# Three small jobs of GpSimd moved to VectorE and TensorE in a fused attention and FP4 feed-forward block

**Profile.** How to read it: one execution, slowest core, us unless ns; L and a number is a source line. 1 busy time by engine, 2 the same in 40 slices (tenths; PEclk the granted TensorE clock), 3 DMA queues, 4 the chain that set the end, 5 groups by cost and what they waited for, 6 DMA issues and landing times.

```text
span 225.5 us, 3677 instructions; the slowest of 8 cores (212.8 to 225.5 us)
## 1 busy us (share of the span) xinstructions
PE 192.7 (85%) x1272; PEld 159.2 (71%) x1272; DVE 165.0 (73%) x364; ACT 113.7 (50%) x225; POOL 128.3 (57%) x183
## 2 busy tenths in 40 slices
PE   0559998839997939998999999888896999999965
PEld 0536865528896627777988888766695888889854
DVE  1668799995778997158287697669795798866782
ACT  3567848917779535346276434532443345244240
POOL 4344566873434881700217288657889988755470
PEclk9999999988885675688888888886886888888889
DMA  6989700000000000000000000000000000000001
GB/s 167 274 279 305 240 7 0 4 0 0 0 3 0 0 3 0 0 1 3 1 3 0 3 0 3 0 0 0 4 0 1 23 26 0 23 23 3 25 23 47
DMA packets 6678, 8.44 MB, mean 37 GB/s; under 512 B 514, under 2 KB 5506, under 8 KB 6660
## 3 DMA queue, kind: packets, MB, share of 16 engines
q1 hardware_dynamic: 6240, 7.67, 11.1%
q10 hardware_dynamic: 420, 0.54, 0.8%
HBM read 7.16 MB, written 1.05 MB: 36 GB/s over the span
## 4 chain that ended last, share of the span: by engine, by line
PE 58%; DVE 18%; POOL 7%; ACT 6%; issue 5%; DMA 5%; SPq 0%; POOLq 0%; ACTq 0%; DVEq 0%
PE banks L967 15%; PE banks L823 6%; PE banks L990 6%; DMA phiT<-x_first 5%; PE banks L876 4%; PE banks L853 4%; PE banks L867 4%; PE banks L940 4%; PE banks L800 3%; PE banks L833 3%; DVE qs L1100 3%; PE banks L899 2%; DVE qa L1103 2%; PE banks L885 2%; DVE sclr L1092 1%
## 5 line engine op out<-in xcount | busy, mean ns | idle before, releaser
L413 POOL TENSOR_SCALAR_AFFINE_SELECT sT<-sT 128x1024 f32<-128x1024 f32 x8 | 9.1, 1135 | 29.9 <-ACT sT L638 29.9
L967 PE MATMUL banks<-guH,f_xqTH 128*128 128x512 f32 (+1 forms) x48 | 21.5, 447 | 0.7 <-DVE f_xqTL L1290 0.7
L967 PE MATMUL banks<-guL,f_xqTH 128*128 128x512 f32 (+1 forms) x48 | 20.6, 429 | 0.0
L967 PE MATMUL banks<-guH,f_xqTL 128*128 128x512 f32 (+1 forms) x48 | 20.5, 426 | 0.0
L990 PE MATMUL banks<-wdH,hTH 128*128 128x256 f32 (+1 forms) x48 | 16.1, 336 | 0.8 <-DVE hTL L1243 0.8
L690 ACT ACTIVATE f_h<-banks 128x704 f32<-128x704 f32 x8 | 6.1, 759 | 20.5 <-PE banks L967 20.5
L467 POOL TENSOR_TENSOR f_hv<-f_h,f_hr 128x704 f32<-128x704 f32 (+2 forms) x10 | 11.5, 1149 | 8.6 <-DVE f_hr L1299 8.6
L1142 DVE SCALAR_TENSOR_TENSOR phiT<-banks,bqk,ex 128x512 f32<-128x512 f32 x8 | 6.0, 751 | 12.4 <-ACT ex L604 12.4
L396 POOL TENSOR_TENSOR guL<-gu_whole,guH 128x512 fp32r<-128x512 f32 (+1 forms) x8 | 9.2, 1157 | 10.2 <-ACT gu_whole L552 10.2
L454 POOL TENSOR_TENSOR f_ha<-f_ha,f_hnsc 128x704 f32<-128x704 f32 (+2 forms) x10 | 11.8, 1183 | 4.9 <-DVE f_ha L1279 4.5
L990 PE MATMUL banks<-wdH,hTL 128*128 128x256 f32 (+1 forms) x48 | 14.4, 300 | 0.0
(11 more groups left out here) (187 smaller groups left out, 659.5 us busy)
## 6 DMA issues: line engine op xcount, KB each, us to landing
phiT<-x_first SPq DMA_DIRECT2D x2, 512.0 KB, 7.4
X<-x_own SPq DMA_DIRECT2D x2, 512.0 KB, 13.9
wmod_sb<-wmod SPq DMA_DIRECT2D x1, 1024.0 KB, 14.4
out<-X SPq DMA_DIRECT2D x8, 128.0 KB, 1.7
raw_d<-w_down SPq DMA_DIRECT2D x1, 704.0 KB, 12.0
raw_gu<-w_gate SPq DMA_DIRECT2D x1, 640.0 KB, 10.3
raw_gu<-w_up SPq DMA_DIRECT2D x1, 640.0 KB, 11.2
wmod_sb<-wmod SPq DMA_DIRECT2D x1, 512.0 KB, 6.5
```

What stands on the lines that cost most here:

```text
L413: nc.gpsimd.affine_select(out=b, in_=b, compare_op=ALU.is_ge, fill=0.0, base=0, pattern=[[0, HPC], [1, P]], channel_multiplier=-1).then_in ...
L967: last = nc.tensor.matmul(banks[:, 3 * p + piece, 0:w], x[:, p, kc, :], g[:, kc, lo:lo + w], start=(n == 0), stop=(n == len(products) - 1))
```

**Timings so far.**

- time, median of 3 runs: 218.22 us (217.68 to 218.7)
- profiled execution, span of its slowest core (core 5): 225.5 us; its cores 212.8 to 225.5 us
- core 0 of the same execution: 215.7 us, mean granted clock 0.937
- core 5: mean granted clock 0.826
- busy on core 5: TensorE, VectorE, ScalarE, GpSimd: 192.7, 165.0, 113.7, 128.3 us
- chain that ended last on core 5: TensorE 58%, VectorE 18%, GpSimd 7%, ScalarE 6%

**Computes.**

```python
mod = (silu(c) @ wmod).reshape(4, 6, 1, -1)
sa, ca, ga, sb, cb, gb = (mod[:, i] for i in range(6))
ga = (2 * (ga >= 0) - 1) * maximum(abs(ga), 0.25)          # gb the same way
h = layernorm(x) * (1 + ca) + sa
x = x + ga * (linear_attention(h) @ Wo.T + bo)             # 16 heads, causal prefix sums
h = layernorm(x) * (1 + cb) + sb
gate, up = fp4(h) @ fp4(w_gate).T, fp4(h) @ fp4(w_up).T    # 704 columns each, blocks of 16
x = x + gb * (fp4(silu(gate) * up) @ fp4(w_down).T)
```

**Change tried.** The result of every feed-forward tile is added to X by VectorE straight from PSUM; the copy by ScalarE, the tile y_sb and the addition on GpSimd go. The rests guL are made by VectorE from the bank in PSUM; the second copy by ScalarE and the tile gu_whole go, and a bank of gate and up weights is now released by VectorE, not by ScalarE. The bias gabo is one row, made and split by VectorE, and enters each attention output by two matmuls with one row of ones; the addition of gabo to X on GpSimd goes. The order of the other work stays.

```diff
 # sync
-                if T < OWN - 1:
-                    sp.wait_ge(F["out"], T + 1)
-                else:
-                    sp.wait_ge(F["last_out"], 1)
+                sp.wait_ge(F["out"], T + 1)
...
 # gpsimd
-            def weights_low(job):
-                n = WEIGHT_JOBS.index(job)
-                kc, lo, w = weight_parts(job)[1]
-                pool.wait_ge(W["weightsH_ready"], n + 1)
-                nc.gpsimd.tensor_tensor(guL[:, kc, lo:lo + w], gu_whole[:, lo % FF:lo % FF + w], guH[:, kc, lo:lo + w],
-                                        ALU.subtract).then_inc(W["guL_ready"], 1)
...
-                nc.gpsimd.tensor_tensor(gabo[:], bo_row, ga_row[:], ALU.mult).then_inc(W["gabo_ready"], 1)
...
-                if there(-3) and T - 3 < OWN - 1:
-                    pool.wait_ge(F["ysb"], T - 2)
-                    nc.gpsimd.tensor_tensor(X[:, T - 3, :], y_sb[:], X[:, T - 3, :], ALU.add).then_inc(F["out"], 1)
...
-                if is_own(s - 1):
-                    pool.wait_ge(S["xn_ready"], (s - 1) // GT * GT + GT)
-                    pool.wait_ge(W["gabo_ready"], 1)
-                    nc.gpsimd.tensor_tensor(x_of(s - 1), x_of(s - 1), gabo[:], ALU.add).then_inc(S["xg_ready"], 1)
...
 # scalar
-                    after(act, W["guL_ready"], last_of_part(n))
-                    nc.scalar.activation(guH[:, kc, lo:lo + w], b[:, 0:w], ACT.Copy)
-                    last = nc.scalar.activation(gu_whole[:, lo % FF:lo % FF + w], b[:, 0:w], ACT.Copy)
+                    last = nc.scalar.activation(guH[:, kc, lo:lo + w], b[:, 0:w], ACT.Copy)
...
-                if there(-3) and T - 3 < OWN - 1:
-                    act.wait_ge(F["y"], T - 2)
-                    after(act, F["out"], T - 3)
-                    nc.scalar.activation(y_sb[:], y_ps, ACT.Copy).then_inc(F["ysb"], 1)
...
 # tensor
-                b = take(BANK[job], (W["weightsH_ready"], n + 1) if n < GU_JOBS else (W["wdL_ready"], n - GU_JOBS + 1))
+                b = take(BANK[job], (W["guL_ready"], n + 1) if n < GU_JOBS else (W["wdL_ready"], n - GU_JOBS + 1))
...
                     for ch in range(DC):
-                        last = nc.tensor.matmul(b[:, 0:D], mergedT[:, u2 % 2, ch, :], woT[:, ch, :],
-                                                start=(ch == 0), stop=(ch == DC - 1))
-                    last.then_inc(S["y_ready"], 1)
+                        nc.tensor.matmul(b[:, 0:D], mergedT[:, u2 % 2, ch, :], woT[:, ch, :], start=(ch == 0), stop=False)
+                    nc.tensor.matmul(b[:, 0:D], onesR[0:1, :], gaboH[:], start=False, stop=False)
+                    nc.tensor.matmul(b[:, 0:D], onesR[0:1, :], gaboL[:], start=False, stop=True).then_inc(S["y_ready"], 1)
...
-                    after(pe, F["ysb"], T - 2)
+                    after(pe, F["out"], T - 2)
...
 # vector
+                dve.wait_ge(W["gabo_step"], 3)
+                dve.wait_ge(in_rows, 16)
+                nc.vector.tensor_tensor(gabo[:], bo_row[0:1], ga_row[0:1], ALU.mult).then_inc(W["gabo_step"], 1)
+                dve.wait_ge(W["gabo_step"], 4)
+                nc.vector.tensor_copy(gaboH[:], gabo[:]).then_inc(W["gabo_step"], 1)
+                dve.wait_ge(W["gabo_step"], 5)
+                nc.vector.tensor_tensor(gaboL[:], gabo[:], gaboH[:], ALU.subtract).then_inc(W["gabo_ready"], 1)
...
+                if job[0] == "gu":
+                    kc, lo, w = weight_parts(job)[1]
+                    nc.vector.tensor_tensor(guL[:, kc, lo:lo + w], b[:, 0:w], guH[:, kc, lo:lo + w],
+                                            ALU.subtract).then_inc(W["guL_ready"], 1)
+                    return
...
-                if T - 3 == OWN - 1:
+                if there(-3):
 
                     dve.wait_ge(F["y"], T - 2)
-                    nc.vector.tensor_tensor(X[:, T - 3, :], y_ps, X[:, T - 3, :], ALU.add).then_inc(F["last_out"], 1)
+                    nc.vector.tensor_tensor(X[:, T - 3, :], y_ps, X[:, T - 3, :], ALU.add).then_inc(F["out"], 1)
...
                 for job in WEIGHT_JOBS_IN.get(s - 1, []):
-                    if job[0] == "wd":
-                        weights_low(job)
+                    weights_low(job)
```

More of the change, by code:

```diff
@@ L151, in adaln_block @@
         woT = sb("woT", [P, DC, D])
-        gabo = sb("gabo", [P, D])
+        gabo = sb("gabo", [1, D])
+        gaboH, gaboL = (sb(n, [1, D], F32R) for n in ("gaboH", "gaboL"))
+        onesR = sb("onesR", [2, P], F32R)
         rows_sb = sb("rows_sb", [P, 2, D])
@@ L195, in adaln_block @@
         brow = sb("brow", [2, 2 * D], stack=prep)
-        ones, onesR = sb("ones", [2, P], stack=prep), sb("onesR", [2, P], F32R, prep)
+        ones = sb("ones", [2, P], stack=prep)
         kvbH, kvb_rest = sb("kvbH", [2, 2 * D], F32R, prep), sb("kvb_rest", [2, 2 * D], stack=prep)
@@ L202, in adaln_block @@
         qs = sb("qs", [P, 2 * D], stack=prep)
-        gu_whole = sb("gu_whole", [P, FF], stack=prep)
         gsign, gabs = sb("gsign", [P, D], stack=prep), sb("gabs", [P, D], stack=prep)
@@ L215, in adaln_block @@
         ha, hs = sb("f_ha", [P, 2, FC * P]), sb("f_hs", [P, FF])
-        y_sb = sb("f_y_sb", [P, D])
         hqTH, hqTL = (x[:].rearrange("p a c n -> p (a c n)")[:, 0:2 * FC * P].rearrange("p (a f n) -> p a f n", a=2, f=FC)
@@ L248, in adaln_block @@
             v_full vext_ready kt_ready ktok_ready scoreA_ready scoreB_ready maskA_ready copyB_ready maskB_ready
-            padded numT_ready numTsb_ready numer_ready den_ready rden_ready merged_ready kv_ready state_ready mT_ready mergedT_ready y_ready xg_ready
+            padded numT_ready numTsb_ready numer_ready den_ready rden_ready merged_ready kv_ready state_ready mT_ready mergedT_ready y_ready
             x1_ready bn1_ready mv1_ready var1_ready rstd1_ready nmr1_ready""".split()
@@ L252, in adaln_block @@
         names = """xn xc h2 xmax xsc xnsc xr xv xa xs xqn xq xT xTH xTL gu sg h hmax hsc hnsc hr hv ha hs hqn hq hTa hTb
-            hqTHa hqTHb hqTLa hqTLb y ysb out last_out pad""".split()
+            hqTHa hqTHb hqTLa hqTLb y out pad""".split()
         F = {n: sem("f_" + n + "_ready") for n in names}
@@ L275, in weight_parts @@
             return "gu", (kc, m * FF + 512 * part, w)
-        def last_of_part(n):
-            return max([m + 1 for m in range(n) if WEIGHT_JOBS[m][3] == WEIGHT_JOBS[n][3]], default=0)
         def phi_of(t):
@@ L390, in query_weights_low @@
                 nc.gpsimd.tensor_tensor(wqkvL[:, :, 0:D], w_raw[:, :, 0:D], wqkvH[:, :, 0:D], ALU.subtract).then_inc(W["qL_ready"], 1)
-            def weights_low(job):
-                n = WEIGHT_JOBS.index(job)
-                kc, lo, w = weight_parts(job)[1]
-                pool.wait_ge(W["weightsH_ready"], n + 1)
-                nc.gpsimd.tensor_tensor(guL[:, kc, lo:lo + w], gu_whole[:, lo % FF:lo % FF + w], guH[:, kc, lo:lo + w],
-                                        ALU.subtract).then_inc(W["guL_ready"], 1)
             def output_weights():
                 pool.wait_ge(in_wo, 16)
-                pool.wait_ge(in_rows, 16)
                 pool.wait_ge(W["gabo_step"], 3)
@@ L474, in _ @@
             for s in range(-1, LAST_SLOT):
-                for job in WEIGHT_JOBS_IN.get(s - 1, []):
-                    if job[0] == "gu":
-                        weights_low(job)
                 if s >= 0:
@@ L938, in attention @@
                         pe.wait_ge(W["wo_ready"], 1)
+                        pe.wait_ge(W["gabo_ready"], 1)
                     for ch in range(DC):
-                        last = nc.tensor.matmul(b[:, 0:D], mergedT[:, u2 % 2, ch, :], woT[:, ch, :],
-                                                start=(ch == 0), stop=(ch == DC - 1))
-                    last.then_inc(S["y_ready"], 1)
+                        nc.tensor.matmul(b[:, 0:D], mergedT[:, u2 % 2, ch, :], woT[:, ch, :], start=(ch == 0), stop=False)
+                    nc.tensor.matmul(b[:, 0:D], onesR[0:1, :], gaboH[:], start=False, stop=False)
+                    nc.tensor.matmul(b[:, 0:D], onesR[0:1, :], gaboL[:], start=False, stop=True).then_inc(S["y_ready"], 1)
                 if is_own(s - 1):
@@ L1207, in attention @@
                     dve.wait_ge(S["y_ready"], u + 1)
-                    dve.wait_ge(S["xg_ready"], u + 1)
+                    if u % GT == 0:
+                        dve.wait_ge(S["xn_ready"], t + GT)
                     nc.vector.tensor_tensor(x_of(t), work("y", t)[:, 0:D], x_of(t), ALU.add).then_inc(S["x1_ready"], 1)
```

**Forecast.** On core 0 it took VectorE to bound weight preparation, TensorE about half the attention units and GpSimd several feed-forward tiles; -0.5 + 0.5 + 1.3 - 2.3 + 0.4 - 0.6 = -1.2 us gave 217.0 us, range 213.5 to 220.0.

**After the run.** The kernel now needs 0.9% more time.

The kernel became slower: 219.96 us (218.88 to 221.41, median of 7 runs) against 217.94 us (217.46 to 218.7, 7 runs of the kernel before on the same chip). The ratio is 1.009, with a 95% interval of 1.006 to 1.012. Executions in which a die ran longer at a lower clock as a whole, or that took over 1.5% more than the fastest of their kernel, are left out of all ratios and medians of spans, and of the kernels with the bias from 128 rows and with the late addition so few are left that only their traces and spans are read. Of the 2.0 us the traces tell where they arise once the span is cut at two events: the first attention output product (woT) and the first gate product (guH).

What follows compares the result with a forecast made beforehand.

Steps and rivals of the forecast that it cites:

- two terms of the sum: Attention: 1.3 us slower; feed-forward: GpSimd's additions gone 2.3 us faster, VectorE's 0.4 us slower, engines meeting less 0.6 us faster.
- TensorE is the chain in about half of the units: Attention, core 0: 16 one-row matmuls at 0.15 to 0.25 us each, paid in about half the units, 1.3 us slower.
- the way to slower that I had named: VectorE bounds feed-forward, 0.42 us a tile; one-row matmuls count in all eight units at upper price: about 221 us; slower 0.24.
- half of a third: Feed-forward, core 0: a third GpSimd addition to X, half hidden, counted with two on the chain as 2.3 us faster.
- GpSimd and VectorE meeting less often: The two engines hold each other up less often: a further 0.6 us faster.
- the two terms: Weight preparation 0.5 us faster; before the own tiles 0.5 us slower, VectorE releasing the bank and doing three gabo operations.

Runs made afterwards that it cites:

- the late addition: Kernel before with only the result's addition to X moved to VectorE, placed behind f_xa in its order: ratio 1.022 (0.993 to 1.051).

**Why the prediction was wrong.**

I forecast 217.0 us, 1.2 us faster; it became 2.0 us slower, 219.96 us against 217.94 us. That this is still inside the range, which ended at 220.0 us, is luck: two terms of the sum failed, attention by 1.6 us and the feed-forward by 2.4 us.

**The main cause: the bias by one-row matmuls costs 2.9 us in attention.** From the first output product to the first gate product it took 43.6 us before on the cores that kept their clock, 46.5 us after on all eight, and 43.6 to 43.7 us with the 16 matmuls alone taken out. The step that failed is "TensorE is the chain in about half of the units: 1.3 us slower". The mechanism was right, but the term was too small in both its factors. The price: I had estimated 0.15 to 0.25 us a matmul, and 1.3 us for half of the 16 is 0.16 us each; the pair measured 0.52 us, 0.26 us each. At that price half of the units make 2.1 us. The count: of the seven distances between the output products of one unit and the next on core 0 five grew by 0.5 to 0.6 us and two by at most 0.1 us (12.6 to 13.1, 7.4 to 8.0, 5.5 to 6.1, 6.0 to 6.1, 6.0 to 6.1, 4.8 to 5.4, 7.4 to 8.0 us). I had taken the count from the chain of work that ended last. But in the unit of 5.5 us, where that chain ran through the other engines, TensorE was busy without a pause, and in each of the two units that hardly grew it had waited 0.3 us for VectorE: it was near its bound in units where the chain did not show it. Of the way to slower that I had named, this half came nearly true, the matmuls counting in almost all units at the upper price.

**Why a matmul over one row is dear.** Two over 128 rows, with the same sum, cost 0.23 us a unit and left the stretch at 44.4 to 44.5 us, 2.0 us less than with one row. With one row the first adds 0.40 us and the second 0.12 us. What comes late is the load of the weights: the one for the first one-row matmul starts 0.31 us after the last matmul of the output product has started, and the one over 128 rows starts together with it. On the way back the next load starts 0.20 us after the last one-row matmul, and 0.02 us after the last one of 128 rows. The Trainium skill, TensorE: Matmul & The Clock Gate, section "Step-by-step: what each phase is for", says that weights are loaded ahead of matmuls in flight where row groups do not conflict or a background buffer takes them, and that the number of rows doesn't matter for the time of a load. On the time the trace agrees, 0.18 us with one row and 0.19 us with 128. Of the loading ahead it shows that it happened from 128 rows to 128 and not from 128 rows to one; which of the two conditions kept the load back is not shown.

**The feed-forward gave nothing.** I took 2.3 us from two of GpSimd's additions to X, which stood on the chain of core 0, and half of a third (their lengths make 2.2 us), 0.4 us of loss for VectorE's, and 0.6 us from GpSimd and VectorE meeting less often: 2.5 us of gain. The stretch measured 73.1 us before and 73.0 us after on the mean, and with this addition alone moved the kernel measured 1.004 of the time before (1.000 to 1.008). The step that failed is to count an operation on the chain at its length. It is worth that only if nothing else is nearly as long. Between f_ha, its last step of rounding a tile's hidden values to FP4, and f_xq, the same for a later tile's input, GpSimd must also wait for a ring through TensorE, ScalarE and VectorE, which had ended only 0.32 us ahead of f_xq; before, the addition filled 0.93 us of that time. When it went, GpSimd waited 0.62 us for VectorE and f_xq took 0.23 us longer, so that a tile came down from 8.52 to 8.29 us. At a granted clock of 0.97 the tiles up to the last gate product gained only 0.5 us (55.8 to 55.3 us), and at 0.94 they lost 0.2 us (56.7 to 56.9 us). Five of eight cores needed 74.0 us for the feed-forward against 72.9 to 73.2 us before, with 0.94 up to the last gate product and 0.90 behind it, where before one of the two parts was always better (0.97, or 1.00 behind). The other three had 0.97 and 1.00 and took 71.3 us. Why the clock fell on these five and not on those three is not shown. The other half of my way to slower did not come: VectorE did not become the bound, with 59.1 us busy in the feed-forward before and 58.5 to 59.1 us after.

**The weights and the bank.** I took 0.5 us of gain and 0.5 us of loss; the start to the first output product went from 95.0 to 94.5 us on the mean of the cores. That neither supports nor refutes the two terms: with the same program up to there, the kernel without the matmuls took 96.2 us. The delays between GpSimd and VectorE shrank as read: two of VectorE's hTL subtractions took 1.51 us together, where one beside GpSimd had taken 1.74 us. But TensorE's wait for its bank, which I had said goes, stayed at 1.01 us for 1.26 us: VectorE's guL now releases it. Its work on the bias row is not the reason, for with the bias back on GpSimd the wait was 1.02 us.

**What adds up, and what stays open.** With the bias undone the kernel took 1.002 of the time before (0.999 to 1.005), where the whole change took 1.009 (1.006 to 1.012): the bias is the loss, and the other two parts together are even. Without the 16 matmuls alone it took 1.003 (1.000 to 1.007); this interval touches that of the whole change, so there the attention stretch decides and not the time. The 2.9 us of attention show as 1.8 us in a core's median span when the matmuls are taken out (216.7 to 214.9 us). In the profiled executions 1.7 us went into a later first output product (96.2 us for 94.5 us on the mean), on cores whose granted clock stayed low for longer after TensorE's idle time ahead of the own tiles (0.61 to 0.65 from its restart on five cores without the matmuls, on one core of the kernel after). That was seen in single executions; its cause was not found.

**What to carry to other kernels.**

A row of a bias added by a matmul is not free on an engine that is near its bound: compare the start of what follows with and without it, and try the full number of rows before a single one. To count where added work will be paid, look at the engine's own waits in each unit, not only at the chain that ended last. Before an operation on the chain is counted as gain, find the next wait of its engine: where another ring ends a fraction of a microsecond earlier, only that fraction is won. Time the parts of a change one by one: here the bias made the loss, the result's addition alone gave nothing, and the rests of the weights were timed only together with it.

**What the runs showed of the hardware that was not expected.**

Between products over 128 rows, matmuls of 256 columns over one row cost 0.52 us for a pair, and over 128 rows 0.23 us, at the full clock. Each one's own duration says the opposite for the first of the pair (0.38 us with one row, 0.47 us with 128). The load of the weights started 0.31 us after the start of the matmul ahead of it with one row, and together with it with 128 rows.

On a row of one partition VectorE took 1.24 us for a copy of 256 elements while GpSimd worked on woT, and 0.41 us for a subtraction after GpSimd had ended. On core 6 of the same execution the subtraction fell beside woT, and there it took 1.37 us. Timeline of core 0 and then of core 6 after:

```profile
76.54 1.44 POOL L389 TENSOR_TENSOR woT<-wo_raw,ga_row 128x512 f32<-128x512 f32 x1
76.89 1.24 DVE L1053 CAST gaboH<-gabo 1x256 fp32r<-1x256 f32 x1
78.16 0.41 DVE L1055 TENSOR_TENSOR gaboL<-gabo,gaboH 1x256 fp32r<-1x256 f32 x1
```

```profile
75.36 1.31 POOL L389 TENSOR_TENSOR woT<-wo_raw,ga_row 128x512 f32<-128x512 f32 x1
75.58 1.37 DVE L1055 TENSOR_TENSOR gaboL<-gabo,gaboH 1x256 fp32r<-1x256 f32 x1
```

So beside GpSimd it took over three times as long. The number of partitions did not matter: with 128 rows instead of one the same two operations took 1.24 and 0.42 us.
